# First FFN of a gated cross-attention stack: hidden blocks of 512 columns, a new place for the weight transposes, and fp8 scalings on ScalarE

## Chip, core and metric

The kernel runs on one core of a Trainium2 chip. The metric is the device time of one execution in microseconds, the median of several runs. Before the change it is 1272.34 us (three runs, 1272.02 to 1273.78).

## What is computed

Two layers, each a gated cross-attention and a gated feed-forward network (FFN), over x of 512 rows (2 sequences of 256) by 512. All in float32 unless said otherwise:

```
x = x + tanh(g_xattn[0]) * xattn0(layernorm(x), ctx)    # 32 query heads, 8 key heads of 128, 512 keys
x = x + tanh(g_ffn[0])   * ffn0(layernorm(x))
x = x + tanh(g_xattn[1]) * xattn1(layernorm(x), ctx)    # 16 query heads, 4 key heads of 96, 768 keys
x = x + tanh(g_ffn[1])   * ffn1(layernorm(x))           # sparse, 1792 hidden columns
```

The change touches ffn0, with W0 (1792, 512) and W1 (512, 1792):

```
def fp8(v):    # per row and per chunk of 128 columns
    scale = max(amax(|chunk|), 1e-4) / 448
    return float8_e4m3(chunk / scale) * scale
D = gelu(fp8(bf16(X)) @ fp8(W0).T + bias0), rounded to bf16
E = fp8(D) @ fp8(W1).T + bias1
```

## The kernel before

**Products.** Each float32 factor is held as a pair of float32r tiles, hi and lo. A product is three matmuls, hi*hi, hi*lo and lo*hi (`product`, L214 to L218). Whatever TensorE (PE) writes into PSUM and is to be a factor again is copied by ScalarE (ACT) into the hi tile, and VectorE (DVE) subtracts that from PSUM into the lo tile (`lo_part`, L221).

**Order.** Nothing is scheduled automatically. Each engine runs its own list of instructions, written by hand, and waits on counting semaphores; an instruction that waits holds up all that stands behind it on its engine. SP issues the DMAs in the same way, and a DMA that waits holds up those behind it.

**First attention layer.** Eight key heads follow each other, each in 16 steps `s` (L799, L1100, L1392). A step computes the scores of one tile of 128 queries (three matmuls), the softmax on DVE and ACT, and transposes the probabilities of the tile two steps earlier (`transposed_probs`, four transposes). ACT's part of a step is `normalise` of the tile before (L1038), the exponential (L1032) and `probs_hi` (L1050). At s = 2, 6, 10 and 14 follow twelve matmuls with the values (`times_v`), and at s = 5, 7, 13 and 15 twelve of the output projection. In all heads but the last, the projections for the next half head fill the steps; in the last head, from s = 8, there are none. A tail of 8 steps finishes the last tiles.

**Weights of ffn0.** They come in 14 groups of [128, 1024]. During the heads they are loaded, quantised by DVE and POOL, and stored to DRAM (`w_scratch`). After the attention's tail SP loads them back (L581 to L586) into three slots. `transpose_group` (L841) transposes a group in eight 128x128 blocks into two PSUM banks; `group_hi` on ACT (L1160) and `group_lo` on DVE (L1495) make hi and lo of them. Seven groups (W0) come before the first row tile, seven (W1) between the first blocks of hidden columns and after them.

**Row tiles of ffn0.** There are four tiles of 128 rows. For each, `row0` on DVE (L1537) does the layernorm and nine fp8 steps over 512 columns (`quantise`, L1455), PE transposes the row (L862), `row_hi` and `row_lo` make the pair. `hidden` (L865) computes four blocks of 448 columns, each a bias matmul (L876) and four products. ACT applies Gelu per block (L1187). Then `quantise` runs nine steps on DVE over all 1792 columns (L1476 to L1492), the last of which multiplies by the scale. PE transposes the result (L895), `hidden_hi` (L1174) and `hidden_lo` (L1530) make pairs, and `down` (L898) multiplies by W1: a bias and 14 products. ACT copies the result into `y16` (L1220), and `add_row` (L1542) adds it to x. PE computes `hidden(t + 1)` ahead of the transposes of tile t.

**Behind ffn0.** The first six weight pieces of the second attention layer pass through two slots `raw`: SP loads one, ACT copies it (`piece_hi`, L315), POOL subtracts (`piece_lo`, L321), then the slot is free. On ACT the six stand behind `hidden_hi(2)` (L1206 to L1208). The projections of the second layer wait for `down(3)` and for these pieces.

## Time and profile before

| what | value |
|---|---|
| median of the runs | 1272.34 us |
| the profiled execution's own time | 1274.0 us |
| its span, first to last instruction | 1272.2 us |
| PE busy, DVE busy, ACT busy, POOL busy | 90%, 60%, 51%, 29% of the span |
| mean granted TensorE clock | 0.952 of full speed |

The profile shows one execution. Its span is what the timeline, the windows and the chain of waits divide up. The granted clock of a window is 1.00 where TensorE runs at 2.4 GHz throughout and 0.50 where it runs at 1.2 GHz throughout. A matmul's duration overlaps the next one's, so the distance of two starts is what one costs in a row of them.

### The profile page before, as it was taken

What the parts mean: (1) busy time and instruction counts of PE and PEld (TensorE: products, weight loads), DVE (VectorE), ACT (ScalarE), POOL (GpSimd) and SP (SyncE); (2) the same over time, 40 slices, a digit from 0 to 9 for tenths busy, and PEclk for the clock granted to TensorE, in tenths of its full rate; (3) what the DMA queues carried; (4) which work ended last, traced back from release to release, by engine and by line L of the source; (5) the groups of instructions that cost most, each with busy time, mean ns of one, the idle gap of its engine ahead of it and who ended that gap; (6) DMA issues with size and microseconds to landing.
All of it is one profiled execution on the core that took longest, in us unless ns stands there. A gap on an engine that the chain in (4) does not pass through costs nothing.

```text
span 1272.2 us, 18852 instructions
## 1 busy us (share of the span) xinstructions
PE 1138.8 (90%) x6196; PEld 948.4 (75%) x6196; DVE 761.3 (60%) x1596; ACT 654.3 (51%) x1669; POOL 365.0 (29%) x266
## 2 busy tenths in 40 slices
PE   3689999999999999987789867899999999577997
PEld 2578888888888888865567656788888888456886
DVE  4356665666656665554677853657566666657563
ACT  3477777777777878763321212555444544533000
POOL 4165656556474646210000220110111200103000
PEclk9789999999999999998879969999999999788999
DMA  5021221212121202111310000120100000212000
GB/s 186 4 83 50 66 68 50 82 49 80 44 74 50 82 33 74 34 65 38 113 45 1 13 25 1 26 92 14 32 20 25 30 8 1 79 50 66 1 1 33
DMA packets 27815, 60.08 MB, mean 47 GB/s; under 512 B 3922, under 2 KB 6995, under 8 KB 27764
## 3 DMA queue, kind: packets, MB, share of 16 engines
q1 hardware_dynamic: 27060, 58.88, 14.9%
q8 instruction: 31, 0.51, 0.2%
q10 hardware_dynamic: 704, 0.53, 0.1%
q14 instruction: 20, 0.16, 0.0%
HBM read 51.01 MB, written 8.39 MB: 47 GB/s over the span
## 4 chain that ended last, share of the span: by engine, by line
PE 65%; DVE 12%; ACT 10%; issue 9%; POOL 2%; DMA 2%; DVEq 0%; ACTq 0%; SPq 0%; POOLq 0%
PE psum L216 19%; PE psum L218 18%; PE psum L217 18%; DVE pairs L221 6%; PE psum L708 5%; ACT pairs L1050 3%; ACT plain L1032 2%; ACT plain L1075 1%; PE psum L777 1%; PE psum L895 1%; POOL pairs L671 1%; DVE plain L449 1%; DVE plain L447 1%; ACT pairs L1080 1%; PE psum L849 1%
## 5 line engine op out<-in xcount | busy, mean ns | idle before, releaser
L216 PE MATMUL psum<-pairs 128*128 128x512 f32 (+7 forms) x1584 | 597.4, 377 | 20.0 <-DVE pairs L221 11.5
L218 PE MATMUL psum<-pairs 128*128 128x512 f32 (+7 forms) x1584 | 569.7, 360 | 0.0
L217 PE MATMUL psum<-pairs 128*128 128x512 f32 (+7 forms) x1584 | 569.5, 360 | 0.0
L221 DVE TENSOR_TENSOR pairs<-psum,pairs 128x512 fp32r<-128x512 f32 (+4 forms) x480 | 280.8, 613 | 350.4 <-ACT pairs L1050 266.7
L216 PEld LDWEIGHTS psum<-pairs 128*128 128x128 f32 (+2 forms) x1584 | 297.7, 188 | 74.5 <-DVE pairs L221 18.3
L218 PEld LDWEIGHTS psum<-pairs 128*128 128x128 f32 (+2 forms) x1584 | 296.3, 187 | 47.8
L217 PEld LDWEIGHTS psum<-pairs 128*128 128x128 f32 (+2 forms) x1584 | 298.1, 188 | 38.0
L321 POOL TENSOR_TENSOR pairs<-plain,pairs 128x512 fp32r<-128x512 f32 (+2 forms) x120 | 161.6, 1352 | 407.5 <-ACT pairs L315 407.5
L345 POOL TENSOR_TENSOR small<-small 128x4 f32<-128x4 f32 (+1 forms) x61 | 56.0, 919 | 421.9 <-DVE small L1510 253.7
L1050 ACT ACTIVATE pairs<-psum 128x512 fp32r<-128x512 f32 (+1 forms) x256 | 129.9, 534 | 74.9 <-PE psum L218 71.9
L708 PE MATMUL psum<-ident,plain 128*128 128x128 f32 x896 | 134.6, 278 | 28.5 <-DVE pairs L221 20.6
L708 PEld LDWEIGHTS psum<-ident,plain 128*128 128x128 f32 x896 | 107.0, 142 | 53.8 <-issue 20.5
L1038 ACT ACTIVATE plain<-plain,small 128x512 f32<-128x512 f32 x128 | 92.6, 723 | 86.3 <-DVE small L1314 86.3
L1032 ACT ACTIVATE plain<-psum,small 128x768 f32<-128x768 f32 x64 | 57.8, 903 | 102.4 <-DVE small L1297 102.4
L1032 ACT ACTIVATE plain<-plain,small 128x512 f32<-128x512 f32 x128 | 91.4, 714 | 3.3 <-DVE small L1304 3.3
L1304 DVE CUSTOM_DVE_ANT_0 plain<-psum,plain 128x512 f32<-128x512 f32 x128 | 87.7, 685 | 8.8 <-issue 8.7
L315 ACT ACTIVATE pairs<-plain 128x512 fp32r<-128x512 f32 (+2 forms) x120 | 72.0, 608 | 17.1 <-DMA plain<-w_qkv 13.0
L1297 DVE TENSOR_REDUCE small<-psum 128x1 f32<-128x768 f32 x64 | 60.6, 947 | 3.9 <-PE psum L218 3.9
L1075 ACT ACTIVATE plain<-psum 128x128 f32<-128x128 f32 x192 | 50.5, 276 | 18.7 <-PE psum L218 18.7
L1318 DVE TENSOR_SCALAR plain<-plain,small 128x768 f32<-128x768 f32 x64 | 42.3, 661 | 2.3
L1344 DVE SCALAR_TENSOR_TENSOR plain<-psum,small,plain 128x512 f32<-128x512 f32 x48 | 35.6, 743 | 10.8 <-PE psum L218 10.8
L895 PE MATMUL psum<-ident,plain 128*128 128x128 f32 x112 | 20.2, 325 | 24.3 <-DVE plain L1492 12.0
(102 smaller groups left out, 889.1 us busy)
## 6 DMA issues: line engine op xcount, KB each, us to landing
plain<-w SPq DMA_DIRECT2D x80, 256.0 KB, 2.6
w_scratch<-plain SPq DMA_DIRECT2D x14, 512.0 KB, 2.6
plain<-w_scratch SPq DMA_DIRECT2D x14, 512.0 KB, 3.3
plain<-w_w SPq DMA_DIRECT2D x14, 512.0 KB, 4.6
plain<-w_qkv SPq DMA_DIRECT2D x24, 192.0 KB, 2.4
plain<-ffn_w SPq DMA_DIRECT2D x14, 256.0 KB, 3.1
plain<-w_o SPq DMA_DIRECT2D x16, 192.0 KB, 2.6
plain<-ctxT SPq DMA_DIRECT2D x4, 512.0 KB, 6.7
```

The lines of the kernel that those rows point to most:

```text
L216: pe.matmul(o, a[0], b[0], start=first, stop=False)
L217: pe.matmul(o, a[0], b[1], start=False, stop=False)
L218: return pe.matmul(o, a[1], b[0], start=False, stop=last)
L221: return dve.tensor_tensor(pr[1], src, pr[0].bitcast(F32), ALU.subtract)
L315: act.activation(dst[0], (raw, raw1)[layer][0:parts, k % RAW_SLOTS, 0:width], ACT.Copy).then_inc(A[layer]["w_hi"], 1)
L321: pool.tensor_tensor(dst[1], (raw, raw1)[layer][0:parts, k % RAW_SLOTS, 0:width], dst[0].bitcast(F32), ALU.subtract).then_inc(A[layer]["ra ...
L708: last = pe.transpose(psum[:, bank, c * P:c * P + P], probs[:, s % 2, (first + c) * P:(first + c + 1) * P], ident[:, :])
L1032: act.activation(dst[:, s % 2, :], src, ACT.Exp, bias=shift[:, s % 4:s % 4 + 1], scale=scale, accum_out=rowsum[:, s % 4:s % 4 + 1]).then_i ...
L1038: act.activation(probs0[:, s % 2, :], probs0[:, s % 2, :], ACT.Copy, scale=rowinv[:, s % 4:s % 4 + 1])\
L1050: act.activation(pt_p[0][:, first:first + tiles, c:c + P], psum[:, bank, 0:tiles * P].rearrange("p (k n) -> p k n", k=tiles), ACT.Copy)\
L1075: last = act.activation(squares[:, to:to + HD0], psum[:, bank, c:c + HD0], ACT.Square, accum_out=sums[:, first + r:first + r + 1])
L1304: dve.tensor_tensor_reduce(logits[:, s % 2, :], psum[:, s % 2, :], nmask[:, place(s)[2], :], 1.0, BIG, ALU.add, ALU.min, to).then_inc(S["s ...
```

## The change

1. **Blocks.** `hidden0` computes blocks of 512, 512, 512 and 256 columns. W0 is stored in SBUF per block (`up_b`), W1 per 128 rows (`down_c`), at other addresses; the first tile's pairs and the hidden pairs (`xt0_p`, `hT0_q`) have new places too.
2. **Groups.** The 14 groups are transposed in the order `ORDER`. Five are at steps 8, 9, 11, 12 and 13 of the last head (`EARLY`), five at steps 0, 1, 2, 5 and 7 of the tail (`TAIL`), four behind the blocks of the second tile (`LATE`). There are two slots instead of three. SP issues the first two loads between the last head's weight pieces 7 and 8.
3. **First tile.** Its layernorm, quantising, row transposes and all four hidden blocks are in the tail (`first_hidden`, `FIRST_BLOCK`).
4. **Scalings on ScalarE.** The two multiplications by a scale over the hidden columns leave DVE. ACT does them with a scale per row and chunk, in 14 instructions of 128 columns each (`divide`, `dequantise`). The rest of the quantising is done in two parts, columns 0 to 1023 and 1024 to 1791, each with its own semaphore counts.
5. **Order.** In the last head, at s = 9, 11, 12, 13 and 15, ACT does `probs_hi` ahead of the exponential. PE transposes the fourth row tile ahead of `down(1)` instead of behind it; the third stays behind `down(0)`. The six `piece_hi` move behind ACT's copy of `y_ps` of tile 2.

```diff
+        ORDER = (0, 1, 2, 3, 6, 4, 5, 9, 10, 11, 12, 13, 7, 8)
+        EARLY = {8: 0, 9: 1, 11: 2, 12: 3, 13: 4}
+        TAIL = {0: 5, 1: 6, 2: 7, 5: 8, 7: 9}
+        FIRST_BLOCK = {2: 0, 3: 1, 5: 2, 7: 3}
+        LATE = (10, 11, 12, 13)
+        BLOCK = [(0, 512), (512, 512), (1024, 512), (1536, 256)]
+        READY = [1, 3, 6, 4]
+        PARTS = [(0, 8), (8, FT)]
@@ SP, in load_weights
             for k in range(FIRST, PIECES):
                 load_piece(sp, layer, heads - 1, k, number(heads - 1, k, True))
+                if layer == 0 and k == 7:
+                    sp.wait_ge(w_stored, GROUPS * 16)
+                    for p in range(2):
+                        load_turn(sp, p)
@@ PE, in attention, one step
+                    if layer == 0 and not current:
+                        if s == 2:
+                            row0(0)
+                        if s in FIRST_BLOCK:
+                            hidden0(0, FIRST_BLOCK[s])
+                        if s in TAIL:
+                            transpose_group(TAIL[s])
+                    if layer == 0 and not more and s in EARLY:
+                        transpose_group(EARLY[s])
@@ PE, behind the tail
-            row0(0)
-            pe.wait_ge(bias_loaded, 32)
-            hidden(S, 0)
             row0(1)
+            for n in range(NB):
+                hidden0(1, n)
+                transpose_group(LATE[n])
             for t in range(TT):
-                if t + 1 < TT:
-                    hidden(S, t + 1)
+                if t > 0 and t + 1 < TT:
+                    for n in range(NB):
+                        hidden0(t + 1, n)
...
-                down(S, t)
-                if t + 2 < TT:
+                if 0 < t < TT - 2:
                     row0(t + 2)
+                down(F[0], t)
+                if t == 0:
+                    row0(2)
@@ ACT, one step
+                    hi_first = layer == 0 and not more and s > HALF and s % 4 != 2
@@ ACT, new
+            def divide(t, p):
+                act.wait_ge(F[0]["inv"], made(2 * t + p))
+                for c in range(*PARTS[p]):
+                    last = act.activation(hid_a[:, c * P:c * P + P], hid16[:, c * P:c * P + P], ACT.Copy, scale=inv_scale[:, c:c + 1])
+                last.then_inc(F[0]["scaled"], 1)
+            def dequantise(t, p):
+                act.wait_ge(F[0]["rounded"], 8 * t + 4 * p + 4)
+                for c in range(*PARTS[p]):
+                    last = act.activation(hid_a[:, c * P:c * P + P], hid_a[:, c * P:c * P + P], ACT.Copy, scale=fp8_scale[:, c:c + 1])
+                last.then_inc(F[0]["hid"], 1)
@@ ACT, per tile
             for t in range(TT):
+                if 0 < t < TT - 1:
+                    for n in range(NB):
+                        gelu(t + 1, n)
+                hidden_hi(S, t)
+                if 0 < t < TT - 2:
+                    row_hi(S, t + 2)
                 if t + 1 < TT:
+                    for p in range(2):
+                        divide(t + 1, p)
+                    for p in range(2):
+                        dequantise(t + 1, p)
...
                 act.wait_ge(S["y_ps"], made(t))
                 act.activation(y16, psum[:, 6, :], ACT.Copy).then_inc(S["y16"], 1)
+                if t == 0:
+                    row_hi(S, 2)
                 if t == TT - 2:
                     for k in range(FIRST):
                         piece_hi(act, 1, k, k, k // 2)
@@ DVE, per tile
             for t in range(TT):
+                if 0 < t < TT - 2:
                     row0(t + 2)
                 if t == TT - 2:
                     for row in range(TT // 2):
                         normalised(row)
+                if t + 1 < TT:
+                    for n in range(NB):
+                        largest(t + 1, n)
+                        if n % 2:
+                            scales(t + 1, n // 2)
+                hidden_lo(F[0], t)
+                if t == 0:
+                    row0(2)
+                elif t + 2 < TT:
+                    row_lo(F[0], t + 2)
+                if t + 1 < TT:
+                    for p in range(2):
+                        rounded(t + 1, p)
+                if t + 1 < TT:
+                    add_row(t)
+                if t == 0:
+                    row_lo(F[0], 2)
```

`largest` is the maximum of a chunk over one block, `scales` the two small operations on it, `rounded` the four steps (mask, floor and factor, add, subtract) over one part.

How the instructions move on ACT in the tail of the first attention layer (`f0_w_ps` counts transposed groups, `f0_xt_ps` the transposed row tile, `f0_h_ps` finished hidden blocks, `a0_pv_ps` finished products with the values). Before, from the last `normalise`:

```order
L1038 ACTIVATE plain<-plain,small 128x512 [waits a0_rowinv]
L1050 ACTIVATE pairs<-psum 128x4x128 [waits a0_t_ps] x2
L1060 ACTIVATE pairs<-psum 128x512 [waits a0_pv_ps]
L1165 ACTIVATE pairs<-psum 128x4x128 [waits f0_w_ps] x14
L1172 ACTIVATE pairs<-psum 128x512 [waits f0_xt_ps]
L1187 ACT_TABLE_LOAD
```

After, from the same place (L1076 is `normalise`, L1088 `probs_hi`, L1196 `group_hi`, L1098 the copy of the attention's output, L1201 `row_hi`, L1215 Gelu):

```order
L1076 ACTIVATE plain<-plain,small 128x512 [waits a0_rowinv]
L1088 ACTIVATE pairs<-psum 128x4x128 [waits a0_t_ps]
L1196 ACTIVATE pairs<-psum 128x4x128 [waits f0_w_ps] x2
L1088 ACTIVATE pairs<-psum 128x4x128 [waits a0_t_ps]
L1196 ACTIVATE pairs<-psum 128x4x128 [waits f0_w_ps] x2
L1098 ACTIVATE pairs<-psum 128x512 [waits a0_pv_ps]
L1201 ACTIVATE pairs<-psum 128x512 [waits f0_xt_ps]
L1215 ACT_TABLE_LOAD
L1215 ACTIVATE plain<-psum 128x512 [waits f0_h_ps]
L1196 ACTIVATE pairs<-psum 128x512 [waits f0_w_ps] x2
```

Two groups stand between the last copies of the attention, the first row tile and its first Gelu follow at once, and the table load for Gelu comes inside the tail.

ACT again, around the copy of `down(2)`. Before, from the row copy of the fourth tile (L1220 is the copy of `y_ps`, L1178 `hidden_hi`, L315 `piece_hi`):

```order
L1187 ACTIVATE plain<-psum 128x448 x4
L1178 ACTIVATE pairs<-psum 128x512 x3
L1178 ACTIVATE pairs<-psum 128x256
L315 ACTIVATE pairs<-plain 128x384 x6
L1220 ACTIVATE plain<-psum 128x512
L1178 ACTIVATE pairs<-psum 128x512 x3
L1178 ACTIVATE pairs<-psum 128x256
```

After, from the `hidden_hi` of the third tile (L1207), with the scalings L1221 and L1228, L1287 the copy of `y_ps`, L337 `piece_hi`:

```order
L1207 ACTIVATE pairs<-psum 128x512 x3
L1207 ACTIVATE pairs<-psum 128x256
L1221 ACTIVATE plain<-plain,small 128x128 x14
L1228 ACTIVATE plain<-plain,small 128x128 x14
L1287 ACTIVATE plain<-psum 128x512
L337 ACTIVATE pairs<-plain 128x384 x6
L1207 ACTIVATE pairs<-psum 128x512 x3
L1207 ACTIVATE pairs<-psum 128x256
```

The scalings of the fourth tile come ahead of the copy of `down(2)`, and the six pieces between that copy and the `hidden_hi` of the fourth tile.

## Rows read from the trace of the kernel before

**Rows 1.** The page, part 4: shares of the chain that ended last, by engine.
```profile
PE 65%; DVE 12%; ACT 10%; issue 9%; POOL 2%; DMA 2%; DVEq 0%; ACTq 0%; SPq 0%; POOLq 0%
```

**Rows 2.** Windows by stage, core 0; columns: us, then as the first row says.
```profile
core 0: us, PE busy (x) PEld busy (x) DVE busy (x) ACT busy (x) POOL busy (x), PEclk, DMA share, GB/s
...
579.71:634.61 54.90, 39.35 (x180) 31.43 (x181) 29.09 (x56) 17.59 (x31) 1.10 (x2) 0.81 0.25 83
634.61:657.30 22.69, 17.18 (x84) 14.02 (x85) 17.18 (x17) 6.13 (x12) 0.00 (x0) 0.89 0.23 73
657.30:675.66 18.36, 16.18 (x61) 12.42 (x62) 11.23 (x20) 3.15 (x6) 0.54 (x1) 0.76 0.00 1
675.66:703.96 28.30, 25.68 (x114) 20.33 (x114) 22.37 (x29) 5.11 (x10) 0.54 (x1) 0.94 0.00 0
703.96:715.68 11.72, 11.72 (x54) 9.35 (x55) 11.21 (x9) 1.63 (x3) 0.00 (x0) 1.00 0.01 1
715.68:741.85 26.17, 13.10 (x64) 10.31 (x62) 21.95 (x22) 5.80 (x13) 13.07 (x8) 0.79 0.16 45
741.85:759.65 17.80, 15.64 (x61) 11.98 (x60) 5.27 (x10) 3.26 (x6) 0.54 (x1) 0.73 0.00 1
```

**Rows 3.** Waits of PE, 546 to 770 us: in total, times, longest.
```profile
PE psum L895 <- DVE plain L1492: 12.0, 1, 12.0
...
PE psum L876 <- DVE pairs L221: 4.8, 3, 1.7
```

**Rows 4.** Lines by form: busy us, mean ns of one, idle before.
```profile
L221 DVE TENSOR_TENSOR pairs<-psum,pairs 128x512 fp32r<-128x512 f32 x260 | 173.1, 688 | 230.9 <-ACT pairs L1050 179.8 <-ACT pairs L1178 15.3 <-ACT pairs L1165 13.5
...
L1038 ACT ACTIVATE plain<-plain,small 128x512 f32<-128x512 f32 x128 | 92.6, 723 | 86.3 <-DVE small L1314 86.3
...
L1050 ACT ACTIVATE pairs<-psum 128x512 fp32r<-128x512 f32 x128 | 74.5, 582 | 32.6 <-PE psum L218 31.9 <-PE psum L708 0.6
...
L1075 ACT ACTIVATE plain<-psum 128x128 f32<-128x128 f32 x192 | 50.5, 276 | 18.7 <-PE psum L218 18.7
```

**Rows 5.** Timeline of PE in the tail: start us, us.
```profile
583.72 0.63 PE L217 MATMUL psum<-pairs 128*128 128x512 f32 x1
584.15 0.63 PE L218 MATMUL psum<-pairs 128*128 128x512 f32 x1
...
589.63 0.50 PE L216 MATMUL psum<-pairs 128*128 128x512 f32 x1 [1.41 <-DVE pairs L221]
...
590.20 0.40 PE L218 MATMUL psum<-pairs 128*128 128x512 f32 x1
```

**Rows 6.** Timeline of DVE, third row tile and the quantising of the second.
```profile
662.59 0.68 DVE L1506 BATCH_NORM_STATS2 small<-plain 128x6 f32<-128x512 f32 x1
...
669.15 0.69 DVE L1492 TENSOR_TENSOR plain<-plain,small 128x512 f32<-128x512 f32 x1
...
678.06 1.09 DVE L1484 TENSOR_SCALAR plain<-plain 128x1792 int32<-128x1792 int32 x1
...
680.31 2.03 DVE L1488 TENSOR_TENSOR plain<-plain 128x1792 f32<-128x1792 f32 x1
```

**Rows 7.** Timeline of DVE, one step of the last head: start us, us.
```profile
553.68 0.15 DVE L1314 RECIPROCAL small<-small 128x1 f32<-128x1 f32 x1
...
556.43 0.15 DVE L1314 RECIPROCAL small<-small 128x1 f32<-128x1 f32 x1
```

**Rows 8.** Timeline of ACT: first pieces of the second attention layer.
```profile
727.06 0.53 ACT L315 ACTIVATE pairs<-plain 128x384 fp32r<-128x384 f32 x1 [7.08 <-DMA plain<-w_qkv]
...
741.85 0.60 ACT L1178 ACTIVATE pairs<-psum 128x512 fp32r<-128x512 f32 x1 [6.24 <-PE psum L895]
```

**Rows 9.** Timeline of POOL, the same stretch.
```profile
723.74 2.17 POOL L321 TENSOR_TENSOR pairs<-plain,pairs 128x384 fp32r<-128x384 f32 x2
...
733.40 5.36 POOL L321 TENSOR_TENSOR pairs<-plain,pairs 128x384 fp32r<-128x384 f32 x2 [1.23 <-ACT pairs L315]
```

**Rows 10.** Timeline of SP: DMA issues around the last store.
```profile
514.76 0.35 SPq L308 DMA_DIRECT2D w_scratch<-plain  x1
```

More of the change, by code:

```diff
@@ L872, in hidden, with transpose_hidden @@
+            def transpose_hidden(S, t):
+                for q in range(4):
                     if S is F[0]:
-                        wait(pe, S["act"], made(t * NB + n - NB))
-                        pe.matmul(psum[:, n, 0:FB], ones[:, :], bias0[:, n * FB:n * FB + FB], start=True, stop=False)
-                    else:
-                        pe.wait_ge(S["eq"], made(t * NB + n))
-                    for k in range(KT):
-                        last = product(pe, psum[:, n, 0:FB], of(xt_p, ALL, k), of(up_p if S is F[0] else up1_p, ALL, k, slice(n * FB, n * FB + FB)),
-                                       k == 0 and S is F[1], k == KT - 1)
@@ L883, in hidden @@
[L883 to L891 removed]
+                        pe.wait_ge(S["hid"], made(2 * t + q // 2))
+                    else:
+                        pe.wait_ge(S["h_done"], made(t * NB, NB) + min(NB - 1, (4 * q + 4) * P // FB))
@@ new lines, in row0, with row_lo, hidden_lo @@
+            def row0(t):
+                norm_row(F[0], t, xh16)
+                row_chunks(t)
+                row_round(t)
+            def row_lo(S, t):
+                dve.wait_ge(S["xt_hi"], made(t))
+                lo_part(dve, xt_of(S), psum[:, 7, :].rearrange("p (k n) -> p k n", k=KT)).then_inc(S["xt_done"], 1)
+            def hidden_lo(S, t):
+                for q in range(4):
+                    tiles = min(4, FT - 4 * q)
+                    dve.wait_ge(S["tr_hi"], made(t * 4 + q))
+                    lo_part(dve, hidden_tiles(S, q), psum[:, 4 + q % 2, 0:tiles * P].rearrange("p (f n) -> p f n", n=P))\
+                        .then_inc(S["tr_done"], 1)
@@ L1570, in _ @@
-            for t in range(TT):
-                dve.wait_ge(S["act"], made(t * NB + NB - 1))
-                quantise(hid16, hid_a, hid_b, FT, quant_h(t), meanwhile(t))
-                if t > 0:
-                    add_row(t - 1)
-                hidden_lo(S, t)
-                if t + 2 < TT:
+                                         op0=ALU.mult, op1=ALU.add).then_inc(F[0]["x_done"], 1)
+            row_lo(F[0], 1)
+            for p in range(2):
+                rounded(0, p)
+                group_lo(LATE[p])
```

414 lines of the change are left out of this document (230 added, 184 removed).

## Prediction

> **What bounds the kernel.** I read the shares of the chain that ended last first: 65% of it is on PE [rows 1], so the kernel is bound by PE where PE is busy, and by whatever PE waits for elsewhere. Then I cut the stretch that the change touches at points that both kernels have, and read each stage's PE busy time and clock [rows 2]. The points are: the last `RECIPROCAL` of the last head (579.71 us), the first matmul of the second tile's hidden block (634.61), the transposes of the first tile's hidden columns (657.30), the start of `hidden(2)` (675.66), of `hidden(3)` (703.96), its end (715.68), the first `hidden_hi` of the fourth tile (741.85), the end of `down(3)` (759.65). The second stage has 39.35 us of PE work in 54.90, at a clock of 0.81; the seventh 13.10 in 26.17. In the seventh PE waits 12.0 us, its longest wait, for the last multiplication of `quantise`; three more waits of PE, 4.8 us together, are for a `lo_part` ahead of a hidden block [rows 3]. So what can be won is idle time and low clock, about 28 us in these two stages, not matmuls: four blocks of 448 take 11.72 us [rows 2], and the new four, with as many columns, about the same.
>
> **Prices.** A copy of [128, 512] from PSUM is 0.58 us on ACT (about 0.55 from start to start), its `lo_part` 0.69 on DVE (0.65) [rows 4]. A matmul of 512 columns costs 0.43 us at 1.2 GHz and 0.23 at 2.4 GHz [rows 5]: twelve cost 5.1 or 2.8. A transposed group is eight small matmuls, taken as 1.0. One tile of `row0` on DVE takes 7.25 us (662.59 to the end of the row at 669.15) [rows 6]. Of the rounding steps over 1792 columns, the single-source ones take 1.09 and the others 2.02 [rows 6]; I scale them by columns, which makes `rounded` 3.9 us for the first part and 3.1 for the second. The new scalings have no row. A [128, 128] copy from PSUM takes 0.28 [rows 4], less an overlap of 0.1: no less than 0.18. The scaled [128, 512] copy from SBUF takes 0.72, the plain one from PSUM 0.58 [rows 4], so scale and source add 0.14: 0.28 and 0.14 make 0.42, an upper bound without overlap. I take 0.30, near the middle: 14 of them 4.2 us, with 2.5 and 5.9 as ends.
>
> The Trainium skill (ScalarE: Activation LUTs, Rules for kernel authors) says that multiplications belong on VectorE. The section What ACT_TABLE_LOAD costs there gives 186 ns plus 0.833 per column, 93 more for a scale held per partition and 93 less by overlap: an estimate of 0.29 for one. By that rule the change pays, per tile, twice 4.1 us on ScalarE for twice 2.02 on VectorE, and the trace has only the 2.02 [rows 6]. By its figure the sum below would be the same within 0.5 us.
>
> **Stage by stage**, before against after:
>
> *Last head, steps 8 to 15.* A step is a loop: DVE's reciprocal, ACT's normalise and exponential, `probs_hi`, DVE's `lo_part`, 2.75 us from 553.68 to 556.43 [rows 7]. A group adds two copies on ACT (1.1) and one `lo_part` behind the second (0.7); the earlier `probs_hi` lets DVE's own `lo_part` run meanwhile. Summed: 0.15 + 0.72 + 0.58 + 0.72 + 1.1 + 0.7, about 4.0, so 1.25 more per step. The groups at s = 8 and 9 are mostly hidden, since step 10 waits for PE's twelve matmuls with the values anyway: 0.6. Those at 11 and 12 cost 1.2 and 1.3, that at 13 beside the output projection 0.8, the first row's layernorm 0.2. Sum **+4.1** (ends 1 and 7).
>
> *Tail, first tile, ten groups gone or placed.* Before 54.90 [rows 2]. After, from the last reciprocal: normalise, `probs_hi` and `lo_part` 2.1; behind these on DVE four operations of `row_chunks` 1.9, a group 1.3 and the last `lo_part` 0.7, which PE's product with the values waits for: 6.0. Then that product at the low clock 5.1, the row's transposes 0.9, its copy and `lo_part` 1.6: 7.6. Then PE is the bound: three blocks of 3.2 (12 x 0.23 and the bias), one of 1.9, 1.5 for a low clock at first, three groups 3.0, two output projections 5.5: 21.5. Then the second tile's row: transposes, ACT's copy behind that of the last group, `lo_part`: 2.9. Sum 38.0: **-16.9**. Hidden here are two of the five groups' copies, DVE's `row_round` and the amax of the blocks (4 x 0.7), all of them beside PE's 21.5; without that cover they would cost some 8. Ends -20 (no low clock) and -12 (a low clock in the two output projections and all blocks).
>
> *Second tile's blocks and four groups.* Before 22.69. After: blocks 11.5, groups 4, then DVE's last group 1.9: 17.4. `divide`, `rounded` and `dequantise` of the first tile are beside it and end about then. **-5.3** (ends -6.5 and -3.5).
>
> *Transposes, `down(0)`, third row.* Before 18.36. Here a new queue forms. On DVE: `hidden_lo(0)` until 3 us after the stage's start, then `row0(2)` 7.25, `rounded` 3.9 and 3.1. On ACT the copy of `y_ps`, which is ready by then, stands behind `dequantise` of the second part (1.8), and `row_hi(2)` stands behind that copy. So: 3.9 for the transposes with DVE's part, 7.25, 7.0, 0.1, 1.8, copies 1.2, DVE's `add_row` 0.8 and `lo_part` 0.7: 22.8. PE idles for about 5. **+4.4** (ends +2 and +7).
>
> *Third tile.* Before 28.30. The wait of 1.6 ahead of `hidden(3)` goes, since the fourth row is transposed ahead of `down(1)`; a low clock at the start of `hidden(2)` remains: **-1.2**. *`hidden(3)`*: 11.7, **0**.
>
> *From there to `hidden_hi` of the fourth tile.* Before 26.17. After, from the end of `hidden(3)`: DVE's `hidden_lo(2)` is done and `divide` of the first part too at 5.5; `rounded` 3.9 and 3.1; `dequantise` 1.8: 14.4. The copy of `y_ps` 0.6. Then the six pieces, which used to run beside DVE's rounding. POOL's part of one takes 1.09 with DVE idle (2.17 for two), against 2.7 (5.36 for two) beside it [rows 9]; a load takes 2.2 (from the slot's release at 723.74 + 1.09 to 727.06) [rows 8, 9], ACT's copy 0.53 [rows 8]. A slot's round is 3.8; two rounds, the second slot's offset of 1.1 and the last copy: 9.3. Only then does ACT reach the `hidden_hi` that PE waits for: 24.3. **-1.8** (ends -5 and +2). The 12.0 us [rows 3] are thus mostly given back by a new wait of some 9 us.
>
> *`down(3)` and what follows*: same work, before 17.80: **0**.
>
> **Sum**: 4.1 - 16.9 - 5.3 + 4.4 - 1.2 - 1.8 = -16.7. The span 1272.2 becomes 1255.5. The profiled execution's own time was 1274.0, 1.7 above the median; the same step on the median of 1272.34 gives 1255.6, said as **1255.6 us**.
>
> **Rivals.**
>
> *The clock stays low (slower).* TensorE falls to 1.2 GHz in this kernel behind waits: 0.81, 0.76 and 0.73 in stages that hold some [rows 2], and the product at 583.72 runs at 0.43 per matmul [rows 5]. With groups in them the steps are longer. If the clock is low from step 11 on to the end of the second tile's blocks, 36 matmuls of the last head, 24 of the tail's output projections and 72 of the blocks (counted at 512 columns) cost 0.2 more each, 26.4 us; that leaves +9.7: 1282. Break-even is at 83 of the 132. For it: the clock of 0.81. Against it: after a wait of 1.41 us the output projection at 589.63 takes 0.57 us for its first two matmuls, 0.29 each [rows 5], and with more PE work in the tail, waits are fewer than before. The Trainium skill (TensorE: Matmul & The Clock Gate, HAM oscillation — how this bites in real kernels) describes bursts between waits that each start cold; by that each of the tail's bursts would be slow, and the row at 589.63 disagrees. Chance 0.06.
>
> *The scalings cost their upper end, 0.42.* Each part of eight then takes 1.0 more, each of six 0.7: 0.7 more in the stage of `down(0)`, where only the last part is in the chain, 1.7 in that of the fourth tile, 1 in the second tile's blocks: 1259. Chance 0.17.
>
> *The groups in the last head are not covered*: each step pays 1.25, and the tail's ping-pong between PE, ACT and DVE over two banks pays 2 more, with low-clock products there: 1255.6 + 3 + 2 + 4, 1264. Chance 0.13.
>
> *The new queues don't form*: DVE and ACT find gaps, the stall behind `down(0)` shrinks to 1 and the pieces' round to 6: 4 and 3 less, 1249. Against it stands ACT's list, in which nothing can overtake. Chance 0.12.
>
> *The early loads come late, so that the groups don't move.* The first two loads wait for all stores; if the last landed after step 8, PE would stand in the last head. The last store is issued at 514.76 [rows 10], and step 9's reciprocal is at 553.68 [rows 7], so it has over 35 us of slack. With it, 1272. Chance 0.04; another 0.05 for sizes between, within 0.2%.
>
> **How the numbers follow.** The forecast has 0.43. A difference under 0.2%, 2.5 us of 1272.3, is about what a measurement of this kernel can't tell from none. Faster: 0.43 + 0.17 + 0.13 + 0.12 = 0.85. Same: 0.04 + 0.05 = 0.09. Slower: 0.06. The stages' ends sum to -30 and -1 if all fall together, which I don't expect; half of the way to each is 1249 and 1264, which is also where the nearer rivals lie. The range goes a little beyond, 1248 to 1266, and leaves out the slower rival, the unmoved one and the sizes between, 0.15, with some misses of the walk itself.
>
> **What would show it.** Right: no stretch of transposes alone behind the tail; the second tile's first block some 13 us earlier than 634.61; then a wait of PE of about 5 us ahead of `hidden(2)`, released by DVE; a wait of 8 to 9 ahead of the fourth tile's third group of transposes, with ACT waiting for loads of `w_qkv` meanwhile. The rest from 741.85 on is as before, shifted. Wrong: a granted clock near 0.5 from 560 to 640, or six pieces that take over 12 us, or an exponential of the last head that moves PE's work there by more than 7.

## The result and the profile after

The changed kernel took **1260.48 us** (median of 8 runs, 1255.03 to 1264.95), the kernel before 1270.99 on the same chip (8 runs, 1268.73 to 1274.48): ratio 0.9902, 95% interval 0.9875 to 0.9929. That is 10.5 us less by the medians, inside the range and on the forecast side; the point forecast was 4.9 us too low. The profiled execution took 1262.28, its span is 1260.5.

The same stages as in [rows 2], cut at the same events of the kernel after (windows by stage):

```profile
core 0: us, PE busy (x) PEld busy (x) DVE busy (x) ACT busy (x) POOL busy (x), PEclk, DMA share, GB/s
583.47:618.32 34.85, 27.46 (x133) 21.66 (x133) 24.17 (x49) 13.19 (x26) 0.55 (x1) 0.90 0.23 73
618.32:636.76 18.44, 16.87 (x85) 13.18 (x85) 11.90 (x17) 12.36 (x34) 0.00 (x0) 0.91 0.22 70
636.76:660.91 24.15, 14.01 (x61) 10.90 (x62) 19.17 (x36) 12.03 (x37) 0.54 (x1) 0.86 0.04 12
660.91:687.62 26.71, 25.57 (x114) 19.21 (x114) 18.78 (x34) 11.21 (x31) 0.54 (x1) 0.93 0.00 1
687.62:699.14 11.52, 11.52 (x54) 8.42 (x54) 5.97 (x14) 4.13 (x10) 1.08 (x2) 1.00 0.00 0
699.14:724.14 25.00, 13.02 (x67) 10.24 (x65) 10.51 (x16) 14.04 (x41) 5.07 (x5) 0.83 0.11 31
724.14:742.99 18.85, 15.90 (x57) 12.50 (x58) 5.17 (x10) 3.13 (x7) 1.54 (x2) 0.68 0.08 22
```

| stage | before | after | moved | forecast |
|---|---|---|---|---|
| last head, from step 6's transposes (549.85, after: 547.10) | 29.86 | 36.37 | +6.5 | +4.1 |
| tail, first tile | 54.90 | 34.85 | -20.1 | -16.9 |
| second tile's blocks, four groups | 22.69 | 18.44 | -4.3 | -5.3 |
| transposes, `down(0)`, third row | 18.36 | 24.15 | +5.8 | +4.4 |
| third tile | 28.30 | 26.71 | -1.6 | -1.2 |
| `hidden(3)` | 11.72 | 11.52 | -0.2 | 0 |
| to the first `hidden_hi` of the fourth tile | 26.17 | 25.00 | -1.2 | -1.8 |
| `down(3)` and after | 17.80 | 18.85 | +1.1 | 0 |
| sum | | | -13.9 | -16.7 |

Two differences lie outside the changed stretch. Step 6 of the last head begins 2.75 us earlier than before, an offset that is there by 100 us, in code that the change doesn't touch, at a granted clock of 0.95 over these 100 us (before: 0.90). And of the 16.7 us that the projections are early (759.65 before, 742.99 after), 4.9 are given back in the second layer. Most of it lies in one run of products of the second FFN, which takes 18.2 us (from 1160.17) in place of 13.9 (from 1176.28), PE busy throughout and the granted clock 0.74. Spans of one kernel vary by such amounts: its eight runs spread over 9.9 us. The stages sum to -13.9, the ratio stands for 12.5 of 1270.99.

PE's waits from 546 to 770 us, first in a list (in total, times, longest), then the three that matter in the timeline. The 12.0 us behind the rounding [rows 3] are gone, and three others stand there:

```profile
PE psum L925 <- DVE pairs L231: 18.6, 5, 12.3
PE psum L897 <- DVE pairs L231: 11.1, 3, 7.6
PE psum L854 <- DVE pairs L231: 4.9, 2, 3.0
PE psum L854 <- DMA plain<-w_scratch: 3.4, 1, 3.4
```

```profile
562.82 0.90 PE L854 MATMUL psum<-ident,plain 128*128 128x128 f32 x3 [3.40 <-DMA plain<-w_scratch]
...
660.91 0.60 PE L897 MATMUL psum<-plain,ones 1*128 1x512 bf16 x1 [7.63 <-DVE pairs L231]
...
725.59 1.30 PE L925 MATMUL psum<-ident,plain 128*128 128x128 f32 x5 [12.28 <-DVE pairs L231]
```

The second and third were forecast (5 and 8 to 9 us); the first was not. For each, the engine that made PE wait, in its timeline.

SP, ahead of the first: the load that the group in step 11 needs (the first of the three L311) stands behind the last weight piece and the two biases. POOL is done with the piece in front, L343, at 557.10, and only then can the piece's load (the second of the two L266) go:

```profile
553.18 4.27 SPq L266 DMA_DIRECT2D plain<-w  x2
557.49 0.34 SPq L588 DMA_DIRECT2D plain<-ffn_b  x1
557.87 0.24 SPq L589 DMA_DIRECT2D plain<-ffn_b  x1
558.16 6.99 SPq L311 DMA_DIRECT2D plain<-w_scratch  x3
```

ACT, ahead of the second: both parts of `dequantise` (L1228), then the copy of `y_ps` (L1287), which PE had finished at 652.84, and `row_hi(2)` (L1201):

```profile
654.08 2.44 ACT L1228 ACTIVATE plain<-plain,small 128x128 f32<-128x128 f32 x8 [7.75 <-DVE plain L1630]
657.13 1.86 ACT L1228 ACTIVATE plain<-plain,small 128x128 f32<-128x128 f32 x6 [0.61 <-DVE plain L1630]
658.89 0.57 ACT L1287 ACTIVATE plain<-psum 128x512 bf16<-128x512 f32 x1
659.37 0.58 ACT L1201 ACTIVATE pairs<-psum 128x512 fp32r<-128x512 f32 x1
```

ACT, ahead of the third: the six pieces (L337) between 714.48 and 724.23, four of them behind their loads, and only then `hidden_hi(3)` (L1207):

```profile
714.48 0.92 ACT L337 ACTIVATE pairs<-plain 128x384 fp32r<-128x384 f32 x2
718.45 0.52 ACT L337 ACTIVATE pairs<-plain 128x384 fp32r<-128x384 f32 x1 [3.05 <-DMA plain<-w_qkv]
...
722.38 0.52 ACT L337 ACTIVATE pairs<-plain 128x384 fp32r<-128x384 f32 x1 [2.11 <-DMA plain<-w_qkv]
...
724.14 1.06 ACT L1207 ACTIVATE pairs<-psum 128x512 fp32r<-128x512 f32 x2
```

### The profile page after: what moved, and what is told of

It reads as the page before. It is cut to its first block, busy times and chain, and to the rows that moved or that the text cites. A ratio compares the mean times of both kernels' runs of the same rounds, so it can differ in the third digit from the quotient of the medians.

```text
span 1260.5 us, 19015 instructions
## 1 busy us (share of the span) xinstructions
PE 1133.7 (90%) x6196; PEld 944.7 (75%) x6196; DVE 746.7 (59%) x1624; ACT 686.9 (54%) x1781; POOL 359.2 (28%) x266
## 4 chain that ended last, share of the span: by engine, by line
PE 61%; issue 12%; DVE 11%; ACT 10%; POOL 2%; DMA 2%; DVEq 0%; ACTq 0%; SPq 0%; POOLq 0%
PE psum L226 18%; PE psum L228 17%; PE psum L227 17%; DVE pairs L231 5%; PE psum L713 5%; ACT pairs L1088 3%; ACT plain L1070 2%; ACT plain L1113 2%; PE psum L785 1%; POOL pairs L676 1%; DVE plain L471 1%; DVE plain L469 1%; PE psum L925 1%; POOL pairs L343 1%; ACT pairs L1118 1%
## 5 line engine op out<-in xcount | busy, mean ns | idle before, releaser
L343 POOL TENSOR_TENSOR pairs<-plain,pairs 128x512 fp32r<-128x512 f32 (+2 forms) x120 | 155.8, 1303 | 430.4 <-ACT pairs L337 430.4
L1088 ACT ACTIVATE pairs<-psum 128x512 fp32r<-128x512 f32 (+1 forms) x256 | 130.0, 534 | 69.7 <-PE psum L228 67.2
L1076 ACT ACTIVATE plain<-plain,small 128x512 f32<-128x512 f32 x128 | 92.5, 723 | 86.8 <-DVE small L1384 86.8
L337 ACT ACTIVATE pairs<-plain 128x512 fp32r<-128x512 f32 (+2 forms) x120 | 72.0, 607 | 10.9 <-DMA plain<-w_qkv 6.7
L1113 ACT ACTIVATION_READ_ACCUMULATOR plain<-psum 128x1 f32 x192 | 39.5, 206 | 0.0
```

What stands on the lines that cost most here:

```text
L337: act.activation(dst[0], (raw, raw1)[layer][0:parts, k % RAW_SLOTS, 0:width], ACT.Copy).then_inc(A[layer]["w_hi"], 1)
L343: pool.tensor_tensor(dst[1], (raw, raw1)[layer][0:parts, k % RAW_SLOTS, 0:width], dst[0].bitcast(F32), ALU.subtract).then_inc(A[layer]["ra ...
L1076: act.activation(probs0[:, s % 2, :], probs0[:, s % 2, :], ACT.Copy, scale=rowinv[:, s % 4:s % 4 + 1])\
L1088: act.activation(pt_p[0][:, first:first + tiles, c:c + P], psum[:, bank, 0:tiles * P].rearrange("p (k n) -> p k n", k=tiles), ACT.Copy)\
L1113: last = act.activation(squares[:, to:to + HD0], psum[:, bank, c:c + HD0], ACT.Square, accum_out=sums[:, first + r:first + r + 1])
```

## Experiments

Each kernel is the changed kernel with one edit, unless said otherwise, and ran 5 to 12 times; ratios are those of its runs to runs of the kernel before on the same chip. The chips differ between rows of the table (r_changed, e_load, e_y16 and e_pieces share one), so rows are compared by their ratios. Runs of one kernel lie up to 9.9 us apart (the changed kernel) and more, so two durations of each profile are compared besides: the **head**, from the reciprocal of step 8 to that of step 15 of the last head, and the **stretch**, from there to the first matmul of the second layer's projections. Each comes from one profile, and the granted clock moves them too. The head leaves out what the group of step 8 costs, since PE transposes it ahead of that reciprocal; where that matters, the last head is counted from step 6's transposes on.

| kernel | median us | ratio to before, 95% | head | stretch |
|---|---|---|---|---|
| before (first profile) | 1272.34 | 1 | 26.03 | 179.9 |
| changed, first profile | 1260.48 | 0.9902 (0.9875 to 0.9929) | 31.34 | 159.5 |
| r_changed: again | 1262.39 | 0.9897 (0.9870 to 0.9924) | 29.58 | 159.2 |
| e_groups_tail | 1269.18 | 0.9969 (0.9949 to 0.9990) | 26.17 | 173.9 |
| e_tile_after | 1259.98 | 0.9909 (0.9882 to 0.9936) | 29.65 | 159.7 |
| e_both_undone | 1271.04 | 0.9986 (0.9968 to 1.0005) | 26.49 | 176.9 |
| e_scale_dve | 1261.54 | 0.9914 (0.9890 to 0.9938) | 30.06 | 159.3 |
| e_exp_first | 1261.06 | 0.9907 (0.9880 to 0.9933) | 31.94 | 159.7 |
| e_load | 1257.78 | 0.9858 (0.9833 to 0.9884) | 27.34 | 161.4 |
| e_y16 | 1257.08 | 0.9843 (0.9818 to 0.9868) | 30.94 | 153.5 |
| e_pieces | 1250.23 | 0.9797 (0.9771 to 0.9822) | 30.80 | 149.5 |
| e_three | 1244.29 | 0.9777 (0.9750 to 0.9805) | 27.37 | 141.6 |
| e_three_dve | 1250.49 | 0.9818 (0.9789 to 0.9847) | 27.35 | 151.7 |
| e_four | 1240.19 | 0.9754 (0.9726 to 0.9782) | 26.45 | 144.3 |

**The yardstick.** The changed kernel with no edit.

> The changed kernel itself, once more, as the yardstick of this chip: 1255 to 1265 us, ratio to the kernel before 0.987 to 0.993. Inside it, if the four gaps of its first profile belong to the program and not to that execution, TensorE again waits near 3.4 us for a DMA ahead of the group transposes in step 11 of the last head, near 7.6 us ahead of hidden tile 2, and near 12.3 us ahead of the last hidden transposes of the fourth tile; if they were chance, at least one of them is absent. The clock, which is not the program's, may move the total by 5 us.

All three waits came again: 2.95, 6.44 and 12.31 us. They belong to the program.

### What the parts of the change are worth

**Five groups back from the last head to the tail.**

```diff
-        EARLY = {8: 0, 9: 1, 11: 2, 12: 3, 13: 4}
-        TAIL = {0: 5, 1: 6, 2: 7, 5: 8, 7: 9}
+        EARLY = {}
+        TAIL = {0: (0, 1, 2), 1: (3, 4), 2: (5,), 3: (6,), 4: (7,), 5: (8,), 7: (9,)}
```

> The changed kernel with one part undone: the five weight groups that are transposed in steps 8 to 13 of the last head are transposed in steps 0 and 1 of the attention's tail. Theory 1 (the last head pays 6.5 us for them, a good part of it the wait for a load; in the tail they would stand on TensorE's path with some 2.9 us each, the cadence of the groups in the kernel before): the last head is 5 to 6.5 us shorter, the tail 11 to 15 us longer, the run 5 to 9 us longer. Rival (in the tail VectorE and ScalarE have the room, and the last head is where both are full): the run is within 2 us of the changed kernel.

0.0072 of the ratio lost against r_changed, 9.2 us: the head 3.4 us shorter than in r_changed (5.2 than in the first profile), the stretch 14.7 longer, 2.9 for each group. Counted from step 6's transposes, the last head is 4.6 shorter than in r_changed (30.01 against 34.61), a little less than the 5 to 6.5 expected. Theory 1 stands.

**The first tile's blocks behind the tail.**

PE's part of the edit, behind the tail; `gelu`, `largest` and `scales` move likewise.

```diff
+            for n in range(NB):
+                hidden0(0, n)
             row0(1)
```

> The changed kernel with one part undone: the first tile's four column blocks and their gelu and maxima follow the attention's tail in place of running inside it. Theory 1 (in the tail TensorE waited for ScalarE and VectorE, so the four blocks of 12 products, some 10.7 us, were nearly covered): the run is 8 to 11 us longer. Rival (the tail's steps with a block were bound by TensorE, and the blocks only stretch them): 2 to 6 us longer.

No difference in time (0.9909 against 0.9897), and the stretch is 0.4 longer. Neither theory had it right; the rival was nearer. The windows say why, from the end of the first row's transposes on: r_changed first, with the blocks in the tail, then e_tile_after, the rest of the tail and the four blocks behind it.

```profile
594.70:616.92 22.22, 20.35 (x105) 15.90 (x105) 14.52 (x30) 7.37 (x17) 0.55 (x1) 1.00 0.20 68
```

```profile
594.86:603.83 8.97, 7.68 (x41) 6.19 (x41) 8.63 (x18) 1.42 (x3) 0.55 (x1) 1.00 0.32 119
603.83:617.44 13.61, 12.12 (x57) 8.77 (x57) 5.87 (x13) 5.67 (x12) 0.00 (x0) 1.00 0.12 39
```

PE is busy 20.35 of 22.22 us in the one, 19.79 of 22.58 in the other. With five groups in it instead of ten, the tail has 1.3 us of idle PE to fill in these 9 us, so blocks in it cost what they cost elsewhere. This expectation contradicted the prediction's own sum, which had priced the blocks in full at this place, and the sum was right.

**Both undone.** The two edits together.

> Both moves around the tail undone: the five early groups in steps 0 and 1 of the tail, and the first tile's blocks behind the tail. Alone, the first cost 8.6 us and the second nothing. Theory 1 (with or without the groups the tail is bound by TensorE once its first product with the values has run, so blocks in it are never covered): within 2 us of the run with the five groups in the tail, 1267 to 1272. Rival (with ten groups in it the tail is bound by ScalarE's and VectorE's copies, and there the blocks are covered): 3 to 8 us longer than that run, 1272 to 1278.

The time can't be told from that of e_groups_tail (0.9986 against 0.9969, intervals overlap), as theory 1 has it; but the stretch is 3.0 us longer where the tile's move alone made 0.4. With ten groups in the tail, waits of 2.40 and 2.35 us appear ahead of groups that, with blocks there, wait none and 1.63: the blocks fill a little of what the groups leave. With both parts undone the kernel is back at 0.9986 of before, though it keeps the blocks of 512, the rows in the tail, ScalarE's scalings, and ten groups in the tail's steps where the kernel before has seven behind it.

**Scalings back on VectorE.** `divide` and `dequantise` on ScalarE do nothing; `rounded` on VectorE has two more multiplications.

```diff
+                dve.tensor_tensor(by_chunk(a), by_chunk(hid16[:, c0 * P:c1 * P]), wide(inv_scale), ALU.mult).then_inc(S["scaled"], 1)
 ...
+                dve.tensor_tensor(by_chunk(a), by_chunk(a), wide(fp8_scale), ALU.mult).then_inc(S["hid"], 1)
```

> The changed kernel with one part undone: the division and multiplication by the fp8 scales are again done on VectorE, as one instruction for each half of the row with the scale broadcast, in place of 28 ScalarE instructions of 0.30 us a tile. Theory 1 (the move to ScalarE takes 3 to 6 us a tile off VectorE, and VectorE is what tiles 1 to 3 wait for): TensorE's waits ahead of hidden tile 2 and the transposes grow, and the run is 2 to 6 us longer. Rival (ScalarE's 8.5 us a tile are as dear in front of the copies that TensorE waits for, as the 7.6 us wait suggests): within 1.5 us of the changed kernel, or shorter, the wait ahead of hidden tile 2 below 6 us.

No difference in time, stretch 159.3 against 159.2. The wait ahead of `hidden(2)` is 8.72 (6.44 in r_changed), that of the fourth tile 11.49 (12.31): a little worse in one queue, a little better in the other. The rival's outcome, though its wait below 6 did not come.

**The exponential first again.**

```diff
-                    hi_first = layer == 0 and not more and s > HALF and s % 4 != 2
+                    hi_first = False
```

> The changed kernel with ScalarE's exponential again ahead of the high part of the transposed probabilities in the second half of the last head. Theory 1 (the earlier high part lets VectorE's low part run during the exponential, about 0.7 us a step): the last head is 2 to 4 us longer in the six steps that have it, and the run 2 to 4 us longer. Rival (the step is bound by the group's copies and, in step 11, by its load): the last head is within 1 us of the changed kernel's.

No difference in time. The head takes 31.94, of it 3.63 of waiting for the load; without their load waits the heads of the other kernels that keep the groups there are 26.3 to 27.9, this one 28.3. So the order is worth 0.4 to 2 us of the head, less than theory 1 had, and these runs can't show it in the time.

### The three waits

**Two loads ahead of two pieces on SP.**

```diff
                 if layer == 0 and k == 7:
                     sp.wait_ge(w_stored, GROUPS * 16)
-                    for p in range(2):
+                    for p in range(3):
                         load_turn(sp, p)
+                if layer == 0 and k == 8:
+                    load_turn(sp, 3)
 ...
-            for p in range(2, GROUPS):
+            for p in range(4, GROUPS):
                 load_turn(sp, p)
```

> The loads of the third and fourth group of the transposed weights go ahead of the last two weight pieces and the biases on the DMA queue. Theory 1 (the group transposes in step 11 waited for a load that stood behind a piece whose slot GpSimd freed at 557): the 3.4 us wait for the DMA is gone, and the last head is 2 to 3.4 us shorter. Rival (VectorE's steps of about 3.9 us bound the last head, and TensorE only waited where it would have waited for VectorE a little later): the wait for the DMA goes but the last reciprocal of the head comes less than 1 us earlier.

The wait for the DMA is gone; the one left in that place is for VectorE, one step on:

```profile
566.50 0.63 PE L856 MATMUL psum<-ident,plain 128*128 128x128 f32 x4 [1.83 <-DVE pairs L231]
```

The head is 2.2 us shorter than in r_changed and 3.6 than in e_y16, which waited 4.55. The stretch behind it is 2.2 longer in this profile. That is the clock: from the last reciprocal to the start of the tail's second block, r_changed first, then e_load,

```profile
582.73:598.84 16.11, 10.59 (x50) 8.51 (x50) 10.68 (x23) 7.00 (x12) 0.55 (x1) 0.89 0.21 66
```

```profile
582.32:601.01 18.69, 13.16 (x49) 10.34 (x49) 10.67 (x23) 7.00 (x12) 0.56 (x1) 0.73 0.17 57
```

2.6 us more go by, all of it PE busy time, and the granted clock is 0.73 in place of 0.89; the waits are the same. The tail's first block with its group takes 5.74 us there in place of 4.14. It takes 5.73 or 5.74 in three of the four profiles with this edit (not in e_three) and 4.14 to 4.16 in the seven without it that have the block in the tail. That the edit makes this is not shown; if it does, part of what the head wins is paid back there. The median is 4.6 us lower and the intervals overlap slightly. Theory 1 holds for the head; how much of it reaches the end is open.

**The down product's copy and the third row first.**

```diff
-                    for p in range(2):
-                        dequantise(t + 1, p)
+                    if t > 0:
+                        for p in range(2):
+                            dequantise(t + 1, p)
 ...
                 if t == 0:
                     row_hi(S, 2)
+                    for p in range(2):
+                        dequantise(1, p)
 ...
                         rounded(t + 1, p)
+                        if t == 0 and p == 0:
+                            row_lo(F[0], 2)
                 if t + 1 < TT:
                     add_row(t)
-                if t == 0:
-                    row_lo(F[0], 2)
```

> In tile 0, ScalarE copies the down product and the third row's high part ahead of the dequantise scalings of tile 1, and VectorE takes the third row's low part between the two halves of the rounding. Theory 1 (the 7.6 us wait ahead of hidden tile 2 is made by the order of ScalarE's and VectorE's queues): it falls to 1.5 to 2.5 us and hidden tile 2 starts 5 to 6 us earlier; part of that, at most 2 us, may come back because VectorE's row of tile 3 and the maxima are then later against TensorE. Net 3 to 6 us shorter. Rival (VectorE's work of 643 to 660 bounds the stage whatever the order): the wait moves behind hidden tile 2, to the transposes of tile 1, and the run is less than 1.5 us shorter.

```profile
658.82 0.38 PE L897 MATMUL psum<-plain,ones 1*128 1x512 bf16 x1 [1.53 <-DVE pairs L231]
```

The wait is 1.53, the median 5.3 us lower than r_changed with intervals that don't overlap, the stretch 5.7 shorter: theory 1. Nothing came back later.

**The pieces behind `hidden_hi(3)`.**

```diff
                         normalised_hi(row)
+                    for k in range(FIRST):
+                        piece_hi(act, 1, k, k, k // 2)
 ...
-                if t == TT - 2:
-                    for k in range(FIRST):
-                        piece_hi(act, 1, k, k, k // 2)
```

> The six fp32r high parts of the second layer's projection weights go behind the fourth tile's hidden high parts and the two normalised rows on ScalarE. Theory 1 (ScalarE's order makes the 12.3 us wait of TensorE ahead of the fourth tile's third group of hidden transposes): that wait falls to 1 to 2 us, the projections start 9 to 11 us earlier, and the run is 9 to 11 us shorter than the changed kernel. Rival (the pieces themselves are on the path: their chain of load, ScalarE, GpSimd took from 714 to 725, and the projections need them): the wait only moves, to the first projection or to the copy of the last down product, which now stands behind the pieces, and the run is at most 3 us shorter.

PE, then ACT of that kernel:

```profile
719.41 0.63 PE L925 MATMUL psum<-ident,plain 128*128 128x128 f32 x4 [2.81 <-DVE pairs L231]
```

```profile
717.78 1.06 ACT L1207 ACTIVATE pairs<-psum 128x512 fp32r<-128x512 f32 x2
...
724.09 0.93 ACT L337 ACTIVATE pairs<-plain 128x384 fp32r<-128x384 f32 x2
727.96 0.52 ACT L337 ACTIVATE pairs<-plain 128x384 fp32r<-128x384 f32 x1 [2.95 <-DMA plain<-w_qkv]
...
733.16 0.53 ACT L337 ACTIVATE pairs<-plain 128x384 fp32r<-128x384 f32 x1 [0.64 <-DMA plain<-w_qkv]
```

The pieces wait for their loads as before, 724.09 to 733.69, but now beside `down(3)`, whose products end when the projections start, at 735.30, with no wait. The stretch is 9.7 us shorter, the median 12.2: theory 1, with a wait of 2.81 where 1 to 2 was expected, and a median beyond the expected 9 to 11. The six pieces' chain was not late for the projections; it stood in front of something urgent.

**All three.**

> The three edits together, on the changed kernel: second layer's high parts later, down copy and third row's parts earlier, two loads earlier. If the three waits are separate, the gains add: 14 to 20 us shorter than the changed kernel (sum of 9 to 11, 3 to 6 and 2 to 3.4), ratio to the kernel before 0.974 to 0.980. If they hide one another: less than the largest of them alone plus 2 us.

The ratio is 0.0120 lower than r_changed's, 15.3 us: inside the expected 14 to 20. All three waits stay mended together (none for the load, 1.52, 2.81), so they are separate. In the profiles the gains add: the stretch is 17.7 us shorter, against 9.7 and 5.7 apart, and the 2.3 more are clock: in e_three the first block of `hidden(2)` takes 1.6 us less than in e_y16 and the second tile's first 1.6 less than in both, while the time from the last reciprocal to the tail's first block is 0.9 longer. In the whole time it isn't shown. By the ratios the three edits alone win 0.0100, 0.0054 and 0.0039, 24.6 us in all, and the rival allows up to the largest alone plus 2 us, 14.8: the measured 15.3 lies between, with an interval of some 0.0026, 3.3 us, to either side of each ratio.

**Scalings on VectorE, on top of the three.**

> The three edits, with the scalings on VectorE. Alone, on the changed kernel, that gave no difference in time, while the wait ahead of hidden tile 2 grew from 6.4 to 8.7 us. Theory 1 (ScalarE's queue hid what the move is worth: the down copy stood behind the scalings, and with the order mended VectorE's two broadcast multiplications a part, 1.22 each, come to the front): hidden tile 2 starts 2 to 2.5 us later than with three edits and the transposes of tile 1 wait 1 to 3 us more; the run is 3 to 5 us longer than with three edits. Rival (TensorE's products cover either place in tiles 2 and 3): within 1.5 us of it.

```profile
657.73 0.39 PE L899 MATMUL psum<-plain,ones 1*128 1x512 bf16 x1 [3.04 <-DVE pairs L231]
...
674.21 1.08 PE L927 MATMUL psum<-ident,plain 128*128 128x128 f32 x4 [3.90 <-DVE pairs L231]
```

Against 1.52 and 1.94 in e_three. The ratio is 0.0041 higher (5.2 us, intervals overlap), the stretch 10.1 longer. Of these 10.1, waits make 3.8: the two above and the last one of the fourth tile, 3.15 against 2.81. Most of the rest is clock. The tail's first block and the second tile's first, which come ahead of both waits, take 1.6 us more each, and `down(1)`, without a wait in it, 1.8 more (e_three first):

```profile
667.69:677.77 10.08, 10.08 (x44) 7.89 (x44) 8.32 (x11) 7.25 (x24) 0.00 (x0) 1.00 0.01 2
```

```profile
676.51:688.40 11.89, 11.89 (x44) 9.10 (x43) 11.29 (x15) 0.60 (x1) 0.00 (x0) 0.83 0.01 1
```

So theory 1 holds by the waits: ScalarE's scalings save some 4 us of waiting once the copy of `y_ps` no longer queues behind them, and nothing before that. In the time it is likely and not shown.

**Two low parts ahead of two maxima.** On e_three, `hidden_lo(0)` takes its first two quarters behind two of the second tile's `largest`.

```diff
                     for n in range(NB):
+                        if t == 0 and n == 2:
+                            hidden_lo(F[0], 0, range(2))
                         largest(t + 1, n)
 ...
-                hidden_lo(F[0], t)
+                hidden_lo(F[0], t, range(2, 4) if t == 0 else range(4))
```

> The three edits and one more: for the first tile, VectorE takes the first two quarters' low parts of the hidden columns after two maxima of the second tile, not after all four. Theory (the 2.5 us wait ahead of the first tile's third group of hidden transposes is the remaining maxima in front of those low parts): that wait shrinks to about 1.1 us, as in the other tiles, and the run is 1 to 1.5 us shorter than with three edits, too little to tell from its time; ratio to the kernel before 0.974 to 0.980. Rival: the wait moves to the next group's release, no change.

The wait fell from 2.51 to 1.18, as the theory has it, and the one ahead of `hidden(2)` rose from 1.52 to 2.83: the gain may have moved there, as the rival says. At 1240.19 us, 0.9754 of before, it is the fastest kernel of the study, but not told apart from e_three.

## Why the prediction held, and where its sizes were off

**Direction and mechanism** were right. No transposes stand alone behind the tail any more (before, seven groups from 596.39 to 609.70), and the second tile's first block comes 16.3 us earlier, where some 13 were forecast. Of r_changed's gain of 0.0103, 0.0072 is gone with the five early groups back in the tail, and 0.0089 with the first tile's blocks behind it too: the new places are most of the gain. Of the forecast 16.7 us, 10.5 came by the medians and 12.5 by the ratio.

**Last head, +4.1 forecast, +6.5 measured.** The working walked steps of PE, ACT and DVE, and left SP out. The rival that weighed the early loads looked only at the stores and the first two loads. The third load's place behind a piece, whose slot POOL frees at 557.10, was not costed: 3.40 us of wait. With it mended (e_load) the last head is 32.37 from step 6's transposes on, 2.5 above before. So the five groups with the first row's layernorm, priced at 4.1, cost 2.5, and the load, priced at nothing, adds 2.2 in r_changed, which has +4.8 where the first profile has +6.5. It is luck that the forecast lies so near to these: two misses in opposite directions.

**Tail and first tile, -16.9 forecast, -20.1 measured.** To the product with the values it takes 6.2 us (6.0 in the sum), from there to the first block 6.4 (7.6), the rest 22.2 (24.4). The clock was mis-sized. The sum had 1.5 us for a low clock in that rest and all twelve products with the values at 0.43 each, where the last five in the first profile come at 0.23; r_changed has 1.00 granted over the whole of the rest, the window above. That also disposes of the slower rival, which had 1.2 GHz in all blocks; the second tile's stage has 0.91.

**`down(0)` and third row, +4.4 forecast, +5.8 measured.** The queue formed as described, with a wait of 7.63 where about 5 was forecast. e_y16 shows that it is the order, not the amount of work: with two orders changed 1.53 is left. The term that was too small is the first, 3.9 for the transposes with DVE's part. DVE, from the stage's start at 636.76:

```profile
636.62 1.27 DVE L1604 TENSOR_REDUCE small<-plain 128x4 f32<-128x512 bf16 x2
...
639.56 1.25 DVE L231 TENSOR_TENSOR pairs<-psum,pairs 128x512 fp32r<-128x512 f32 x2
642.00 1.02 DVE L231 TENSOR_TENSOR pairs<-psum,pairs 128x512 fp32r<-128x512 f32 x2 [1.19 <-ACT pairs L1207]
642.94 0.68 DVE L1536 BATCH_NORM_STATS2 small<-plain 128x6 f32<-128x512 f32 x1
```

`row0(2)` begins 6.2 us after the start, since the second tile's four `largest` and two `scales` (to 639.6) stand ahead of `hidden_lo(0)`. The prediction has `hidden_lo(0)` done after 3 us; e_four, with two of the four `largest` behind its first half, shortens PE's wait there by 1.3. The rest of that walk came out 0.9 shorter. Its 3.9 and 3.1 for `rounded` are right (3.85 and 3.14 measured from 650.11 on), but not by its working: 6.2 us scaled by columns make 3.6 and 2.7. With these the sum would be 1.6 further off, since both stand in the fourth tile's stage too.

**Fourth tile, -1.8 and 0 forecast, -1.2 and +1.1 measured.** The pieces' round took 9.7 us (714.48 to 724.23) against 9.3. The wait of PE is 12.28, not some 9: PE had its first two groups transposed at 713.30, while ACT was still at `dequantise` (until 714.10) and had the copy of `y_ps` ahead of it. The prediction's 9 counts only the pieces, and not the end of `dequantise`, that copy, or the high and low part behind the pieces. e_pieces shows what stood there to be won. The prediction named the wait and treated it as given.

**Scalings**: 0.305 each (eight in 2.44), where 0.30 was taken; the rival of 0.42 falls. The Trainium skill (ScalarE: Activation LUTs, What ACT_TABLE_LOAD costs) gives an estimate of 0.29, and the trace agrees within 0.02. Its rule there that multiplications belong on VectorE (Rules for kernel authors) is not borne out here: moved back they win nothing in e_scale_dve, and lose 1.5 and 2.0 us of wait in e_three_dve, where PE waits for a `lo_part` on VectorE.

**The sum.** -13.9 in the changed stages against -16.7. The 2.4 us of the last head, 1.4 of the third row and 1.7 at the fourth tile, with 1.0 in the second tile's blocks, outweigh the 3.2 us that the tail gave more; small ones make up the rest.

## What to carry to other kernels

When a step is moved, walk all its queues, SP's included: a load that is early in the program can stand behind one that waits for a slot. Before pricing the new place of cheap, patient work (a weight's conversion, a scaling) as cost, look at what is behind it on its engine, and put whatever the busiest engine waits for in front; here three changes of order won about as much as the whole change (0.0120 and 0.0103 of the ratio). And moving work between two engines may show its worth only when the queue that hides it is in order: the waits of e_three_dve say so, its time does not settle it, and so a part that measures as nothing may be worth testing again after the next wait is gone. Before a difference between two profiles is put down to an edit, compare the granted clock of stages that the edit doesn't touch.

## What was not expected of the hardware

**The clock behind a short wait is not set by that wait.** The first block of `hidden(2)`, a bias and twelve products of 512 columns, starts in e_y16 after a wait of 1.53 us and in e_three after 1.52. The windows of that block, first e_y16, then e_three:

```profile
658.82:663.70 4.88, 4.88 (x14) 3.43 (x14) 4.49 (x8) 3.39 (x12) 0.14 (x1) 0.65 0.01 2
```

```profile
651.82:655.10 3.28, 3.28 (x14) 2.28 (x14) 3.18 (x5) 1.80 (x7) 0.00 (x0) 1.00 0.00 0
```

At a granted clock of 1.00 (2.4 GHz) it takes 3.28 us, at 0.65, a mean of the two levels, 4.88. After 3.04 us of wait (e_three_dve) it again took 3.27, after 2.83 (e_four) 4.80, and after 6.44 (r_changed) its twelve products took 5.50 against 3.02. Nor is the clock that a block starts with the one it keeps: in e_y16 the first three of the twelve products start 0.34 and 0.24 apart, the fourth to the eleventh 0.42 or 0.43, so the clock fell inside the block, with PE busy. The second tile's first block with its group, behind a wait of 1.86 or 1.87, took 4.15 in e_three and 5.72 to 5.74 in the ten other profiles that have this wait there. So 0 to 2.5 us hang on what the runs don't explain, at each such place, and sums over stages with waits can't be closer than that. What decides it was not tried.

**The engine that is waited for.** Each of VectorE's two broadcast multiplications of 1024 columns takes 1.22 us (e_scale_dve), ScalarE's eight instructions in the place of one take 2.44; the part is faster by itself on VectorE, and the kernel is not.
